# Normalise steps one by one over four steps, statistics nine blocks ahead, and the sort's second pass six steps later

**Trace summary.** The page is one execution under the profiler, slowest core; times in us unless marked ns, Lnnn a source line. Parts: engine busy times, 40 slices in busy tenths (PEclk is TensorE's granted clock), DMA queues, the critical chain, the costliest instruction groups (busy, mean ns, idle before and its releaser), DMA issues. The chain is left out here.

```text
span 1370.7 us, 23283 instructions
## 1 busy us (share of the span) xinstructions
PE 1164.5 (85%) x6835; PEld 785.5 (57%) x6835; DVE 675.9 (49%) x2446; ACT 771.2 (56%) x1445; POOL 458.2 (33%) x423
## 2 busy tenths in 40 slices
PE   4968677698758676289999999999994999999998
PEld 2645445476435444156666666666671666666665
DVE  9956545597445551046555555566652122222222
ACT  3856446597446555155555555555551566666665
POOL 3045444402454443305555555555533000000000
PEclk9989779799788888689999999999996999999999
DMA  7645335565444422203333333333342788888886
GB/s 220 207 161 174 125 129 171 196 212 193 141 130 157 132 103 100 51 17 46 54 54 53 55 54 54 54 56 51 45 86 28 232 260 257 258 257 265 255 253 213
DMA packets 162764, 190.54 MB, mean 139 GB/s; under 512 B 57956, under 2 KB 82444, under 8 KB 162413
## 3 DMA queue, kind: packets, MB, share of 16 engines
q1 hardware_dynamic: 124636, 144.39, 35.1%
q0 software_dynamic: 23920, 19.29, 9.1%
q10 hardware_dynamic: 14112, 25.70, 4.9%
HBM read 93.01 MB, written 96.30 MB: 138 GB/s over the span
## 5 line engine op out<-in xcount | busy, mean ns | idle before, releaser
L1140 POOL DMA_INDIRECT node_sums<-rowout,row_i x98 | 155.0, 1582 | 196.0 <-ACT rowout L1407 173.5
L896 DVE TENSOR_TENSOR rowout<-bank,xin 128x512 f32<-128x512 f32 x98 | 67.8, 692 | 248.0 <-PE bank L974 248.0
L820 PEld LDWEIGHTS bank<-wo_sb,s 128*128 128x128 f32 x784 | 113.2, 211 | 129.9 <-issue 129.9
L820 PE MATMUL bank<-wo_sb,s 128*128 128x128 f32 x784 | 117.2, 298 | 73.2 <-issue 46.6
L430 POOL DMA_INDIRECT edges_by_src<-pay,rank_i x98 | 97.7, 997 | 166.8 <-DVE rank_i L629 124.1
L430 POOL DMA_INDIRECT edges_by_low<-pay,rank_i x98 | 96.6, 986 | 138.1 <-DVE rank_i L629 111.2
L618 DVE SCALAR_TENSOR_TENSOR picked<-bank,onehot 128x256 bf16<-128x256 f32 x196 | 71.7, 419 | 137.8 <-PE bank L775 94.3
L974 PEld LDWEIGHTS bank<-wo_sb,s 128*128 128x128 f32 x784 | 102.8, 191 | 47.8 <-issue 47.8
L72 POOL DMA_INDIRECT yin<-node_h,er x98 | 94.8, 968 | 66.6 <-issue 29.3
L715 ACT ACTIVATE xn<-xin,nbias,rnorm 128x128 f32<-128x128 f32 x230 | 108.8, 489 | 13.9 <-DVE nbias L548 13.5
L1177 DVE SCALAR_TENSOR_TENSOR h<-bank,b_sb,hT 128x512 f32<-128x512 f32 (+1 forms) x75 | 55.6, 741 | 121.7 <-PE bank L1479 110.6
(11 more groups left out here) (198 smaller groups left out, 2387.3 us busy)
## 6 DMA issues: line engine op xcount, KB each, us to landing
xin<-in_x_dram SPq DMA_DIRECT2D x196, 256.0 KB, 4.1
node_h<-xn SPq DMA_DIRECT2D x98, 256.0 KB
node_sums<-rowout SPq DMA_DIRECT2D x98, 256.0 KB
yin<-node_sums SPq DMA_DIRECT2D x98, 256.0 KB, 4.1
out_dram<-rowout ACTq DMA_DIRECT2D x98, 256.0 KB, 4.0
border_sums_by_tile<-border_sums SPq DMA_DIRECT2D x24, 256.0 KB, 2.1
pay<-edges_by_low POOLq DMA_DIRECT2D x1, 2058.0 KB, 9.4
edges_by_low<-pay,rank_i POOLq DMA_INDIRECT x98
```

Source lines behind the costliest of these rows:

```text
L820: last = nc.tensor.matmul(BANK_O[:, j * P:(j + 1) * P], s3[:, (k - 3) % 3, j * P:(j + 1) * P], wo_sb[:, m, :], start=True, stop=True)
L896: nc.vector.tensor_tensor(rowout[:, q, :, :].rearrange("p t f -> p (t f)"), BANK_O[:, :], xin[:, q, :, :].rearrange("p t f -> p (t f)"), A ...
L1140: nc.gpsimd.indirect_dma_start(out=ysum, out_offset=bass.IndirectOffsetOnAxis(ap=row_i[:, t % 2, j:j + 1], axis=0), in_=urow[:, t % 2, j, ...
```

**Timings so far.**

- time, median of 3: 1376.88 us (1376.59 to 1378.55)
- profiled execution: 1372.55 us, span 1370.7 us
- granted clock of TensorE, mean: 0.919
- TensorE busy: 1164.5 us, 85%
- VectorE busy: 675.9 us, 49%
- ScalarE busy: 771.2 us, 56%
- GpSimd busy: 458.2 us, 33%
- end of the first stage (SyncE's first load of sorted edges): at 551.34 us

**Computes.**

```python
h = jnp.maximum(_layernorm(x, axis=-1), 0.0)       # x is 50000 x 128
gs = jnp.dot(rbf, w_rs)                            # 12500 edges, src and dst among the 50000 nodes
gp = jnp.dot(rbf, w_rp)[:, None, :] * pij[:, :, None]
gd = jnp.dot(rbf, w_rd)[:, None, :] * dij[:, :, None]
xx = _resmlp(h, ...)                               # silu(h + silu(silu(h) w1 + b1) w2 + b2) wout
xs, xp, xd = (_resmlp(h, ...)[dst] for three more MLPs)
s = xx + segment_sum(gs * xs, src)
p = segment_sum(gp * xp[:, None, :], src)
d = segment_sum(gd * xd[:, None, :], src)
y = s + (pa * pb).sum(-2) + (da * db).sum(-2)      # pa, pb = split(p w_pp); da, db = split(d w_pd)
out = x + _resmlp(y, ...)
```

**Change tried.** The 20 normalise steps of a batch, which stood in eight parts and were emitted four parts to a step in two steps of each four, are emitted singly, five to a step in four steps, each between two statistics, two picks or two pairs of one-hots. Statistics are made nine blocks ahead in place of seven. The second pass of the sort begins at step 56 in place of 50, and its last chunk ends at step 99, past the last block (97), so VectorE's loop is two steps longer. TensorE's seed of the running counts stands at the end of its step. One-hots are made in the same number and in as many steps as before.

```diff
-            passes = (Pass(0, 0, 8, 10, by_low), Pass(1, 50, 58, 60, by_src))
+            passes = (Pass(0, 0, 8, 10, by_low), Pass(1, 56, 64, 66, by_src))
+            LAST = max(NB, passes[1].chunks + 5 * (CHUNKS - 1) // 2 + 2)
...
             def stats_at(k):
 
-                blocks = (2 * k + 2, 2 * k + 3) if k < 5 else (k + 7,)
+                early = ((2, 3), (4, 5, 6, 7), (8, 9), (10, 11), (12, 13), (14,), (15,))
+                blocks = early[k] if k < len(early) else (k + 9,)
                 return [b for b in blocks if b < NB]
 
-            def parts_at(k):
...
-                for B in range(3, len(batches)):
-                    p = k - (batches[B][0] - 3)
-                    if p in (0, 1):
-                        todo += [(B, 4 * p + i) for i in range(4)]
-                return todo
+            def norm_steps_at(k):
+
+
+                for B, (b, n) in enumerate(batches):
+                    first, steps = ((0, 1), (0, 1), (1, 1), (3, 3))[B] if B < 4 else (b - 5, 4)
+                    if B and first <= k < first + steps:
+                        each = -(-LN_OPS // steps)
+                        return [(B, i) for i in range(1, LN_OPS + 1) if (i - 1) // each == k - first]
+                return []
...
-                    def picks(ps, c, half):
+                    def picks(ps, c, half, between):
...
+                            between()
...
-                    for k in range(NB):
-                        blocks, todo = stats_at(k), parts_at(k)
+                    for k in range(LAST):
+                        blocks, todo, pick = stats_at(k), norm_steps_at(k), picks_at(k)
+
+                        def next_norm_step():
+
+                            if todo:
+                                norm_step(*todo.pop(0))
                         centre(k + 1)
-                        for b in blocks[:1]:
-                            stats(b, 0, TB)
-                        rectify(k + 1)
-                        for b in blocks[1:]:
-                            stats(b, 0, TB)
-                        for B, p in todo[:1]:
-                            ln_part(B, p)
-                        pick = picks_at(k)
+                        for b in blocks:
+                            for j in range(TB):
+                                stats(b, j, j + 1)
+                                if k >= 7:
+                                    next_norm_step()
+                            if b == blocks[0]:
+                                rectify(k + 1)
+                        if not blocks:
+                            rectify(k + 1)
                         if pick:
-                            picks(*pick)
-                        for B, p in todo[1:2]:
-                            ln_part(B, p)
+                            picks(*pick, next_norm_step)
...
+                        while todo:
+                            next_norm_step()
+                        if pick:
+                            ranks(*pick)
...
-                            if k == ps.bases:
-                                seeds(ps)
...
+                        for ps in passes:
+                            if k == ps.bases:
+                                seeds(ps)
```

More of the change, by code:

```diff
@@ L486, in stats, with norm_step @@
                             last.then_inc(st_done, 1)
-                    def ln_part(B, part):
+                    def norm_step(B, i):
                         b, n = batches[B]
@@ L496, in ln_part @@
                         V_ = nc.vector
-                        def after(i):
-                            dve.wait_ge(ln_done, at0 + i)
-                        if part == 0:
+                        needs = {4: 1, 5: 2, 6: 4, 7: 6, 8: 6, 9: 7, 10: 9}.get(i, i - 1 if i > 10 else 0)
+                        if needs:
+                            dve.wait_ge(ln_done, at0 + needs)
+                        if i == 1:
                             dve.wait_ge(st_done, b + n)
                             V_.tensor_tensor(t[1], st[:, :, 1], st[:, :, 4], ALU.subtract).then_inc(ln_done, 1)
+                        elif i == 2:
@@ L503, in ln_part @@
                             V_.tensor_tensor(t[0], st[:, :, 1], st[:, :, 4], ALU.add).then_inc(ln_done, 1)
+                        elif i == 3:
                             V_.tensor_tensor(t[2], st[:, :, 2], st[:, :, 5], ALU.add).then_inc(ln_done, 1)
-                        elif part == 1:
-                            after(2)
+                        elif i == 4:
                             V_.tensor_tensor(t[1], t[1], t[1], ALU.mult).then_inc(ln_done, 1)
+                        elif i == 5:
@@ L508, in ln_part @@
                             V_.tensor_scalar(mean, t[0], 0.5, None, ALU.mult).then_inc(ln_done, 1)
-                            after(4)
+                        elif i == 6:
                             V_.scalar_tensor_tensor(out=t[1], in0=t[1], scalar=F / 4.0, in1=t[2], op0=ALU.mult, op1=ALU.add).then_inc(ln_done, 1)
-                        elif part == 2:
-                            after(6)
+                        elif i == 7:
                             V_.tensor_scalar(t[2], t[1], 1.0 / F, EPS, ALU.mult, ALU.add).then_inc(ln_done, 1)
+                        elif i == 8:
@@ L514, in ln_part @@
                             V_.tensor_scalar(t[3], t[1], -0.5 / F, -0.5 * EPS, ALU.mult, ALU.add).then_inc(ln_done, 1)
-                            after(7)
+                        elif i == 9:
                             V_.tensor_single_scalar(t[4].bitcast(i32), t[2].bitcast(i32), 1, op=ALU.arith_shift_right).then_inc(ln_done, 1)
-                        elif part == 3:
-                            after(9)
+                        elif i == 10:
                             V_.tensor_scalar(t[5].bitcast(i32), t[4].bitcast(i32), -1.0, float(0x5f3759df), ALU.mult, ALU.add).then_inc(ln_done, 1)
-                            after(10)
+                        elif i in (11, 14, 17):
@@ L521, in ln_part @@
                             V_.tensor_tensor(t[0], t[5], t[5], ALU.mult).then_inc(ln_done, 1)
-                        elif part == 4:
-                            after(11)
+                        elif i in (12, 15, 18):
                             V_.tensor_tensor(t[0], t[0], t[3], ALU.mult).then_inc(ln_done, 1)
-                            after(12)
+                        elif i in (13, 16):
                             V_.scalar_tensor_tensor(out=t[5], in0=t[0], scalar=1.5, in1=t[5], op0=ALU.add, op1=ALU.mult).then_inc(ln_done, 1)
[L527 to L540, removed]
@@ L541, in ln_part @@
+                        elif i == 19:
                             if B >= 2:
@@ L546, in ln_part @@
                             V_.scalar_tensor_tensor(out=r, in0=t[0], scalar=1.5, in1=t[5], op0=ALU.add, op1=ALU.mult).then_inc(ln_done, 1)
-                            after(19)
+                        elif i == 20:
                             V_.scalar_tensor_tensor(out=nb, in0=mean, scalar=-1.0, in1=r, op0=ALU.mult, op1=ALU.mult).then_inc(ln_done, 1)
@@ L598, in corrections, with onehots @@
                         nc.vector.tensor_reduce(corr[:, :], equal[:, :, :, :].rearrange("p c j i -> p (c j) i"), AX.X, ALU.add).then_inc(s_corr, 1)
-                    def onehots(ps, k):
-                        for t in ps.made(k):
+                    def onehots(ps, k, between):
+                        for n, t in enumerate(ps.made(k)):
                             last = nc.vector.tensor_scalar(onehot[:, t, :], digits_h[:, :], digit_f[:, t:t + 1], None, ALU.is_equal)
+                            if n % 2:
+                                between()
                         last.then_inc(s_oh, 1)
@@ L645, in _ @@
                         stats(b, 0, TB)
-                    for part_ in range(8):
-                        ln_part(0, part_)
+                    for i in range(1, LN_OPS + 1):
+                        norm_step(0, i)
                     digits(passes[0])
-                    for k in range(NB):
-                        blocks, todo = stats_at(k), parts_at(k)
-                        centre(k + 1)
-                        for b in blocks[:1]:
-                            stats(b, 0, TB)
-                        rectify(k + 1)
-                        for b in blocks[1:]:
-                            stats(b, 0, TB)
-                        for B, p in todo[:1]:
-                            ln_part(B, p)
-                        pick = picks_at(k)
+                    for k in range(LAST):
[3 more added lines that the diff above has]
+                                norm_step(*todo.pop(0))
+                        centre(k + 1)
+                        for b in blocks:
[7 more added lines that the diff above has]
+                            rectify(k + 1)
                         if pick:
-                            picks(*pick)
-                        for B, p in todo[1:2]:
-                            ln_part(B, p)
```

(7 more changed lines are left out.)

**Forecast.** The first stage's pace was taken as set between GpSimd's scatters and VectorE's rank picks. 1376.9 - 17 (normalise steps) + 4 (later second pass) + 2 (earlier statistics) = about 1366 us, range 1346 to 1388.

**Outcome.** The kernel now needs 0.79% more time.

The changed kernel takes 1380.06 us (median of 40 runs), the kernel before 1368.86 us (median of 40): a ratio of 1.0079, 95% interval 1.0063 to 1.0096, so 0.8% or 11 us slower. The forecast was 1366 us, faster; the measured time lies inside its range and on its other side. Medians are of all runs, but a ratio compares fast runs alone (within 1.5% of the fastest run of their kernel), so where the kernel before has slower ones, as 8 of its 23 beside the first four kernels of the experiments, a ratio and the quotient of the medians differ by up to 0.3%.

The account below looks back on a forecast made before the run.

Parts of the forecast that it names:

- The pace is set between the scatters, which need ranks, and VectorE: First stage, until 551.34 us: GpSimd's scatters wait about 120 us for ranks inside the passes, VectorE 84.1 us for running counts.
- The normalise steps lose about 1.5 us a batch, and 15 to 18 us of that reach the scatters: VectorE, first stage: spacing dependent normalise steps saves 25 us over about 17 batches, 15 to 18 us reaching the scatters.
- The second pass six steps later costs 4 us: End of the sort: six steps without picks cost 24 us, using up 24.7 us of slack and some 4 us more.
- Statistics further ahead cost 1 to 2 us: Input loads: statistics made two blocks further ahead leave them less time, priced at 1 to 2 us.
- The named way to the other side: VectorE only waits longer for running counts, 14 scatters queue behind the last block: 1388 us; chance of slower 0.29.

Follow-up runs that it names:

- the first four kernels of the experiments: Changed kernel: second pass back at step 50, 1371.30 us; runs of seven, 1299.78 us. Kernel before: later second pass alone, 1354.58 us; runs of fourteen, 1380.40 us.

**Why the prediction was wrong.**

**The main cause.** The changed kernel is slower (1380.06 against 1368.86 us, ratio 1.0079) because all scatters of the edge sort now go in unbroken runs of 14. In the profiled execution of the kernel before, 4 of the 14 pairs of chunks (of seven scatters each) went as two runs of seven with a pause of 1.7 to 2.9 us between them. These measurements show it:

- In the traces, a pair in two runs took 26.9 us to the start of the next on the mean, a pair in one run 30.2 us in the kernel before and 30.1 us in the changed one. Four pairs at 3.3 us are 13 us, where 11 were lost.
- While the second seven scatters of a pair ran, TensorE was busy for 8.79 of 8.9 us after a pause and for 2.60 us without one, both in the kernel before.
- The changed kernel with the sort's second pass put back to its old steps kept every pair in one run and kept the loss (ratio 1.0075). The kernel before with the second pass alone moved had three pairs in two runs and lost nothing (0.9980).
- With GpSimd made to wait for each chunk of seven to land, the changed kernel took 1299.78 us, 0.957 of the kernel before, and the kernel before with the same wait 1310.76 us, 0.956 of its own companion runs. Without long runs the two schedules are not told apart, within some 0.7%.
- The kernel before, made to scatter each pair in one run of 14, took 1380.40 us against 1361.73, ratio 1.0162. That is more than the four pairs explain, and part of it is the wait that forces the runs, which starts the first one 6 us later.

**"The pace is set between the scatters, which need ranks, and VectorE": half right.** They do take turns, but the forecast took the scatters for passive takers of ranks. In the second half of a run of 14 the other engines mostly stand: in the changed kernel TensorE was busy for 2.42 of 8.9 us there, against 6.91 in the first half, on the mean of 14 pairs. That is the dead time of a cycle, and less work on VectorE did not shorten it.

**"The normalise steps lose about 1.5 us a batch, and 15 to 18 us of that reach the scatters": this step failed.** The saving is there: VectorE was busy for 656.9 us in place of 675.9, and the second rank of a pair followed the first in 6.5 to 7.9 us in 12 of the 14 pairs, where it had taken up to 11.8. But seven scatters take 8.9 us. The old clumps of normalise steps came on two steps of every four, while pairs of chunks came on every fifth. Three times, at steps 17 and 18, 37 and 38, and 77 and 78, a clump fell on both steps in which the second chunk's ranks are picked, and just there the ranks came 11.5 to 11.8 us apart and GpSimd got its pause; the fourth pause, with ranks 9.4 us apart, is not explained by this, as other pairs with half a clump on them stayed joined. The even load removed the delay and with it the pause; that the place of the normalise steps did this, and not another part of the change, is read from these traces and was not run alone. Six pairs of the first pass took 181.2 us in place of 170.6, a loss of 10.6 us where I had a gain. On VectorE most of the saved time came back as waiting: 154.1 us idle in front of the picks against 137.8. What a shorter VectorE stretch would do to GpSimd's pauses had no term in the forecast.

**"The second pass six steps later costs 4 us": mis-sized, and of no weight.** Alone it measured a ratio of 0.9980 (0.9942 to 1.0018). In that trace the six steps without picks took 17.2 us, not 24, and gave back 22.4 us at the end.

**"Statistics further ahead cost 1 to 2 us": not refuted.** Waits for loaded blocks of 12.4 us appeared on VectorE, all in the time between the two passes (at 282 to 305 us). Alone the earlier statistics measured 1.0028 (0.9992 to 1.0065), 4 us on the middle value and none within the interval.

**The named way to the other side was half the answer.** It said that VectorE's faster stretches would only lengthen its waits for the running counts, and that a run of 14 would form behind the last block. The first is what happened. But ten of the 14 pairs, the last among them, went in runs of 14 before the change already; what was new was the same in the other four, and what a run of 14 cost was the standstill of the rest. The rows for this were in the trace before the change: the windows from 458.4 to 465.9 us of the kernel before, inside a run of 14, read

```profile
458.40:465.90 7.50, 0.57 (x3) 0.60 (x4) 0.65 (x4) 0.58 (x1) 5.95 (x6) 0.70 0.06 17
```

with only GpSimd (5.95 us) at work. A stretch in which every engine but one is idle was the place to ask what a faster VectorE would trigger.

**What to carry to other kernels.**

Where a time of many microseconds passes with one engine busy and all others idle, find what that engine does before making anything else faster; here it was a run of indirect scatters, and a wait for landing after every seven, 2 to 3 us long, was worth 4.3% of the kernel. Smoothing the load of an engine that feeds another can join the other's bursts: compare the spacing of the feeds with the length of a burst (7.9 against 8.9 us here). An uneven schedule may be holding such a pause open by accident, so count the bursts before and after, not only the busy time.

**What the runs showed of the hardware that was not expected.**

- After about seven indirect scatters in a row from GpSimd (1.27 us each), steps of the other engines that wait for a signal come late: 0.67 and 0.91 us of idle time between dependent VectorE instructions of 0.17 us, and 3 to 5 us on ScalarE and TensorE. One ScalarE instruction that waits for TensorE alone started 3.72 us after ScalarE was free, though by the profile the transposes it waited for had ended 8 us before. Six pairs took 181.2 us in runs of 14 and 141.9 us in runs of seven.
- A pause of 1.7 to 2.9 us after seven scatters is enough, also without a wait for landing in the kernel: in the four pairs of the kernel before that had one, TensorE was busy for 8.79 of the next 8.9 us, in the ten pairs without one for 2.60.
- What in a long run makes signals late stays open. A pause both shortens the run and gives its transfers time to land, and the two were not separated; nor was a late signal followed to its first cause.
